# Rows of the experts' output numbered by partition, and the result's stores issued by another engine

### Which function is being tuned?

```python
x = x + ...                                   # two attention blocks and a first expert layer come before
flat = layernorm(x)                           # 8192 x 128, f32
probs = softmax(flat @ router_w.T)
topk_probs, topk_idx = top_k(probs, 2)
gates = topk_probs / (sum(topk_probs) + 1e-9) # each token: 2 of 8 experts
h = silu(flat @ w1[e].T) * (flat @ w3[e].T)   # hidden width 341
y = h @ w2[e].T
out = x + gates[e1] * y[e1] + gates[e2] * y[e2]
```

### What does the change do?

The tile `ids` now numbers a token p*64+t rather than t*128+p, so the row of y that takes a token's answer moves with it; the loads of y read accordingly, each partition 16 neighbouring rows (8 KB) where it read 16 rows that lay 64 KB apart (512 bytes each). Where X and the result lie is unchanged, so the stores still write 512-byte pieces. The four stores and the wait for them move from SyncE's program to the end of ScalarE's.

```diff
@@ attend_route, gpsimd
-                step(nc.gpsimd.iota(ids[:], pattern=[[P, T]], base=0, channel_multiplier=1))
+                step(nc.gpsimd.iota(ids[:], pattern=[[1, T]], base=0, channel_multiplier=T))
@@ experts_routed, sync
-                yv = y.rearrange("(k t p) d -> k p t d", k=2, p=P)
+                yv = y.rearrange("(k p t) d -> k p t d", k=2, p=P)
                 for q in range(NQ):
                     qs = slice(q * QT, (q + 1) * QT)
                     sp.dma_start(F[:, qs, :], yv[0, :, qs, :]).then_inc(z_in[q], 16)
                     sp.dma_start(Z[:, qs, :], yv[1, :, qs, :]).then_inc(z_in[q], 16)
-                ov = out.rearrange("(t p) d -> p t d", p=P)
-                for q in range(NQ):
-                    sp.wait_ge(added, 2 * q + 2)
-                    sp.dma_start(ov[:, q * QT:(q + 1) * QT, :], X[:, q * QT:(q + 1) * QT, :]).then_inc(x_out, 16)
-                sp.wait_ge(x_out, 16 * NQ)
@@ experts_routed, scalar, after its loop
+                ov = out.rearrange("(t p) d -> p t d", p=P)
+                for q in range(NQ):
+                    act.wait_ge(added, 2 * q + 2)
+                    act.dma_start(ov[:, q * QT:(q + 1) * QT, :], X[:, q * QT:(q + 1) * QT, :]).then_inc(x_out, 16)
+                act.wait_ge(x_out, 16 * NQ)
```

### What does the profiler show before the change?

One profiled execution on the slowest core, in us unless ns is written; L12 is line 12 of the kernel. 1 busy time (PEld: TensorE's weight loads), 2 busy tenths in 40 slices (PEclk: granted clock), 3 DMA queues, 4 the chain that ended last, 5 costly groups with the idle time before them and its releaser, 6 DMA issues. The chain is left out here.

```text
span 3398.6 us, 54152 instructions
## 1 busy us (share of the span) xinstructions
PE 2498.4 (74%) x16350; PEld 1670.6 (49%) x16350; DVE 2272.1 (67%) x4140; ACT 1368.7 (40%) x2278; POOL 1103.7 (32%) x1035
## 2 busy tenths in 40 slices
PE   0342122699999999999458888751579999959993
PEld 0342122444444444444436666551568888836662
DVE  9999899778878788787654444478844444423333
ACT  6220100478878788786524444300421111112221
POOL 0000200677777500000046666650002222224442
PEclk9999999899999999999569899755589999979997
DMA  5999799455645445452131111115335555434446
GB/s 174 364 358 410 307 393 379 158 175 178 216 157 205 175 170 209 165 207 91 50 50 46 47 48 48 35 7 188 113 122 160 157 160 160 128 104 129 126 124 200
DMA packets 233818, 568.58 MB, mean 167 GB/s; under 512 B 52113, under 2 KB 93944, under 8 KB 225134
## 3 DMA queue, kind: packets, MB, share of 16 engines
q1 hardware_dynamic: 146006, 376.34, 32.3%
q10 hardware_dynamic: 56152, 163.80, 13.0%
q0 software_dynamic: 31552, 27.13, 3.6%
HBM read 443.12 MB, written 125.87 MB: 167 GB/s over the span
## 5 line engine op out<-in xcount | busy, mean ns | idle before, releaser
L1885 PE MATMUL at_out<-at_pt,top_H 128*128 128x512 f32 x2048 | 930.8, 601 | 29.8 <-ACT at_agg L1737 29.8
L1727 ACT ACTIVATE at_rl<-at_qrow,at_less,at_steep 128x512 f32<-128x512 f32 x1024 | 742.9, 803 | 81.4 <-DVE at_pt L1813 56.7
L1813 DVE SCALAR_TENSOR_TENSOR at_pt<-at_rl,at_turned 128x1024 f32<-128x1024 f32 x512 | 626.6, 1224 | 155.0 <-PE at_out L1885 84.7
L1885 PEld LDWEIGHTS at_out<-at_pt,top_H 128*128 128x128 f32 x2048 | 372.7, 190 | 433.2 <-issue 390.4
L2104 PE MATMUL at_out<-at_parts,at_a 128*128 128x258 f16 x4096 | 461.0, 273 | 11.4 <-ACT at_parts L2133 11.4
L2104 PEld LDWEIGHTS at_out<-at_parts,at_a 128*128 128x128 fp8e4 x4096 | 399.4, 98 | 65.0 <-issue 11.5
L907 POOL DMA_INDIRECT rec<-at_part x304 | 395.0, 1299 | 106.6 <-issue 89.5
L1165 POOL DMA_INDIRECT edges_GT<-tab,gat_RC x320 | 341.4, 1067 | 226.5 <-DMA edges_GT<-tab,gat_RC 144.6
L2052 POOL DMA_INDIRECT slots<-at_Y,at_dest x128 | 122.8, 960 | 398.4 <-DVEq L2278 362.3
L652 PE MATMUL pack_bp<-top_weights,sort_recs 128*128 128x8 bf16 x1696 | 76.0, 170 | 233.7 <-DMA sort_recs<-in_adj_dram 233.7
L2550 PE MATMUL ex_hp<-ex_XS,ex_WB 128*128 128x512 f32 (+1 forms) x472 | 218.3, 599 | 2.0 <-DMA ex_WB<-wts 2.0
(11 more groups left out here) (550 smaller groups left out, 3577.4 us busy)
## 6 DMA issues: line engine op xcount, KB each, us to landing
sort_recs<-in_adj_dram SPq DMA_DIRECT2D x212, 512.0 KB, 8.9
at_adj<-in_adj_dram SPq DMA_DIRECT2D x192, 512.0 KB, 7.3
adjT<-at_turned ACTq DMA_DIRECT2D x64, 1024.0 KB, 5.0
at_a<-adjT SPq DMA_DIRECT2D x128, 512.0 KB, 3.5
bucket_raw<-in_adj_dram ACTq DMA_DIRECT2D x120, 512.0 KB, 10.2
ex_WB<-wts SPq DMA_DIRECT2D x42, 533.0 KB, 3.6
y<-f_YB ACTq DMA_DIRECT2D x64, 256.0 KB, 2.4
f_YB<-y SPq DMA_DIRECT2D x16, 1024.0 KB, 10.5
```

The source lines that it names most:

```text
L1727: ins = nc.scalar.activation(RL[v % NBUF][:, k, :], qrow[:], ACT.Relu, bias=less[:], scale=steep[:, u:u + 1])
L1813: nc.vector.scalar_tensor_tensor(out=PT[v % NBUF][:], in0=RL[v % NBUF][:], scalar=1.0, in1=AT[v // VP % 2][:, 2 * (v % VP):2 * (v % VP) + ...
L1885: ins = nc.tensor.matmul(OUT[:], H[:, u, :], PT[v % NBUF][:, k, :], start=(u == 0), stop=(u == T - 1))
```

### What were the times without the change?

| what | value |
|---|---|
| time, median of 3 runs | 3402.65 us (3397.93 to 3403.32) |
| time of the profiled execution | 3400.26 us, span 3398.6 us |
| TensorE busy over the span | 2498.4 us (74%) |
| DMA queue of the loads, over the span | 376.34 MB |
| last indirect DMA into y begins | at 3351.42 us |
| first load of y issued | at 3353.99 us |
| last load of y issued | at 3375.26 us |
| last add on VectorE begins | at 3388.03 us |

### Did it help?

The edit hardly moved the run time (-0.31%).

| | before | after |
|---|---|---|
| median of 8 runs each | 3400.69 us (3395.44 to 3403.32) | 3389.59 us (3387.89 to 3391.91) |
| time, after over before | | 0.9969, 95% interval 0.9959 to 0.9980 |
| span of the profiled execution | 3398.6 us | 3387.4 us |
| `ids` written (POOL, first instruction that the change touches) | 2474.72 us | 2472.16 us |
| last indirect write into y begins | 3351.42 us | 3348.94 us |

The spans differ by 11.2 us. The tail, in which the changed transfers run, is 8.72 us shorter; the other 2.5 us were already there when `ids` was written, ahead of everything that the change touches. From there to the last indirect write both executions took the same time: 3351.42 - 2474.72 = 976.70 us before, 976.78 us after.

A forecast was written before the change was run, and what follows sets the result against it. DMA alone was taken to bound the last 45 us: loads 28.8 us plus stores 12.1, together 41. Faster loads take off 8.4 us, of which 7 were counted, giving 3395.5 us, 8 times in 10 between 3391 and 3401.

The forecast's parts named there:

- Main cause: Loads of y at the kernel's end: larger pieces reach 410 GB/s instead of 291, taking 20.5 us, so 8.4 us come off.
- the discount for the stores: Kernel's end: stores sharing the engines with outstanding loads delay the last load, so 7 us are taken of 8.4.
- the worst case: Kernel's end: three stores ahead of the last load, which lands at about 3385 us as before; only some 3.6 us won.
- The DMA engines are already full: Last 45 us: engines busy without a gap, so stores from ScalarE's queue by themselves gain nothing.
- The way to the slower side: Indirect writes into y: rows farther apart land 2.5 us longer, 39 steps lose 1 us each, end about 3435 us; slower 0.08.

### Why the prediction missed

The prediction was 3395.5 us, with 3391 to 3401 as its range; the measured median is 3389.59, below both. It named the right place and the right main cause, and made the gain too small. Of the 5.9 us between forecast and measurement, 1.7 lie in the gain of the changed transfers, 2.0 in the time that the forecast started from, and 2.4 outside the changed transfers (0.15 go the other way by rounding).

- **Main cause: the loads of y move faster in larger pieces. Right.** The renumbering lets each partition read 8 KB in one piece. The eight loads of y carry 8.39 MB; in pieces of 512 bytes they moved at 291 GB/s, in pieces of 8 KB at 424. From the first load's issue to the last one's landing it took 31.7 us before (3353.99 to 3385.71) and 23.4 us after (3351.11 to 3374.51): 8.3 us, where the prediction worked out 8.4 from the 410 GB/s of the adjacency's loads early in the kernel. At the measured 424 the same sum gives 9.0, so part of that closeness is luck. With the numbering changed alone, the stores left in SyncE's queue, the last load landed as early as with the whole change, 25.55 against 25.57 us after the last indirect write began, and the kernel gained 0.25% (0.16 to 0.34%); the stretch from that write to the end took 38.8 us, with the whole change 38.5, before 47.2. With pieces of 2 KB the rate was 393 GB/s. Issuing the 512-byte loads from two queues left it at 290, so it was not one queue's issuing that held them. The other 0.4 us by which the stretch to the end got shorter, 8.7 in all, come from the first load, issued 2.17 us after the last indirect write began where it took 2.57 us.
- **Why 512-byte pieces are slower: open.** The prediction took the profile's packets for pieces when it set the adjacency's 3.6 KB at 410 GB/s against the old loads; but the profile counts those in packets of 2 KB too (8.15 MB in 4146), like the loads in pieces of 2 KB that moved at 393 GB/s. The old loads moved at 389 GB/s for their first 0.7 us, so the DMA engines could move them faster than 291. The form of the issue changed together with the pieces: each old load stood behind a MOVE_SHAPE instruction, the new ones have none, and no run changed that alone. The Trainium skill, "DMA: Bandwidth & Descriptors", section "Why small descriptors are slow (HBM only)", names a fixed cost of about 3 cycles for each packet, beside 32 bytes a cycle, as one of two reasons. By it alone 512 bytes would take 19 cycles and 8 KB 259, an estimate of 1.17 for the ratio of the rates if each 512-byte row is a packet, and of 1.03 with the packets of 2 KB that the profile counts. The trace agrees in direction, but 424 over 291 is 1.46, and that decides.
- **Failed step: the discount for the stores.** The prediction took 7 us of the 8.4, since stores in a queue of their own would share the engines with loads and delay the last one; at worst, with three stores ahead of it, only 3.6 us would be left. The measured loss is nothing: the last load landed 25.57 us after the last indirect write began with the stores in ScalarE's queue and 25.55 with them in SyncE's, and what followed that landing took 12.89 us before and after the change (partly by chance: after it 0.3 MB less was left to store, but the last megabyte moved slower). Stores moved just 0.55 MB of 4.19 before the last load landed, since the engines moved about as many packets of one queue as of the other, and a packet of the loads had become 8 KB where one of the stores is 512 bytes: from 3368.5 to 3371 us 132 packets of loads and 131 of stores, 0.96 and 0.07 MB. Nor was the worst case a loss of that kind: with the stores moved and the old loads kept, 1.86 MB of stores went ahead, the last load landed 2.0 us later, but the stores so done were missing afterwards, and the rest took 2.1 us less (from the last indirect write to the end 47.0 us against 47.2). The discount is 1.4 us of the miss; without it the prediction's sum gives 3394.2 us, still above what was measured.
- **"The DMA engines are already full": wrong, though harmless.** The records showed them busy without a gap at 291 GB/s. With stores among the same loads they moved 372 GB/s at the same busy share (1.06 and 1.08). The stores' own part of the change is therefore near nothing for two other reasons. With the old loads, early stores delay the last load by 2.0 us and shorten what follows it by 2.1, not more, as the DMA engines then stand idle for 1.6 us before the last store, which must wait for the last add. With the new loads, SyncE is free in time anyway and begins the first store as early as ScalarE does. From the last indirect write to the end, the two traces of the whole change take 38.46 and 38.44 us, the one with the numbering alone 38.77.
- **The base and the range.** The 7 us were taken from 3402.65, the median of three runs; over eight it was 3400.69. From there the 8.72 us by which the stretch from the last indirect write to the end got shorter give 3392.0, inside the range. The measured median is 2.4 us lower still. In the profiled executions 2.5 us of difference stood already when the first instruction that the change touches began (2474.72 against 2472.16 us), and over seven traces that point moved by 6.2 us with no regard to what was changed. A second comparison of the whole change gave 9.1 us between the medians and a ratio of 0.9971 (0.9960 to 0.9982). The kernel before took 3398.72 us there (11 runs) and 3399.33 in another 33 runs; from these the 8.72 us give 3390.0 and 3390.6, within about 1 us of the 3389.59 that both comparisons measured for the changed kernel. So 8.7 us are shown to be the change's; that the rest is spread between executions is argued from those start times, and the intervals leave room for it. The range's low end of 3391 us left no room for such a spread.
- **The way to the slower side: did not come.** Rows written by one indirect DMA lie farther apart, but landed in 2.1/2.7/3.9 us (least, median, most) before and after, and GpSimd waited 159.8 us in all for the next answers where it had waited 161.2.

### What carries over to other kernels?

Where a transfer ends a kernel, choose the numbering of the rows in DRAM for the load that is waited for, not for the writes that are hidden: a changed numbering and the view that reads it made 8.39 MB land in 8.3 us less and cost the scattered writes nothing. Pieces of 2 KB already gave most of the rate. Before moving an issue to another engine, ask whether the issue is slow or is held up by the transfers in front of it, and for an early store, whether the last store still waits for the last load and its adds. Where two queues share the DMA engines, compare the sizes of their packets: here the engines moved about as many of each.

### What did the runs show of the hardware that was not expected?

A busy share of one is not the highest rate. All at a share above 1: 512-byte loads alone 291 GB/s from one queue, 290 from two, 512-byte stores alone 346, and both together 372. A second queue of the same loads adds nothing and a queue of stores adds 28%. A 2 KB packet of these loads took about 115 ns of an engine's time with loads alone and about 86 ns with stores beside it, as the loads in pieces of 2 KB did (85 ns): estimates from the queue's share and packets (105.7% and 3083 in 21 us, 70.3% and 1573 in 12 us, 104.7% and 1964 in 10 us). So the 512-byte rows do not cost the engines a fixed extra time; what holds the loads at 291 GB/s when they run alone was not found. The Trainium skill, "Trainium Kernel Development and Optimization", section "Key Constraints", says that all issuing queues run on the same 16 DMA engines and that several issuers only save issue time. The two queues of loads agree (290 GB/s). Loads and stores in two queues moved more together than either alone; whether the second queue or the mix of loads and stores brings that, no run here tells.

The last megabyte of the stores ran at about 290 GB/s instead of 346 after the change, as the end of this row shows (kernel after, GB/s in 40 slices from 3374.5 to 3386 us):

```profile
GB/s 345 349 347 349 344 349 344 351 349 345 349 345 349 351 346 344 347 347 347 347 342 335 342 319 271 319 305 294 294 292 287 292 294 289 289 289 289 294 253 48
```

Before, the last store held 343 GB/s from 3392.5 to 3395.5 us. With the numbering changed alone and with the stores moved alone it was near 290 as well, so either part by itself brings it. The pieces took no longer: the queue's share fell from 113.6% in that stretch before to 89.5% from 3382.8 to 3385.8 us after, so fewer were under way at a time. It costs some 0.6 us (1.05 MB at 290 against 346) and stays open.
